# Two and three PSUM banks, in place of three and two, in a pair of small-head attentions

## What was changed

The two numbers of banks change places. The scores then use banks 0 and 1, the transposed scores banks 2, 3 and 4. The instructions, their operands' shapes and their order on each engine stay the same; a score waits for the maximum of two steps ago (three before), a transposed score for the exponential of three steps ago (two before).

```diff
             NG, LAG = B * 4, 32
-            S1, S2 = 3, 2
+            S1, S2 = 2, 3
             ROWS = 9 * HD
```

## The program it belongs to

```python
q = (x @ Wq + bq).reshape(B, T, 16, 8); k = ...; v = ...
scores = jnp.einsum('bqhd,bkhd->bhqk', q, k) * 8 ** -0.5
# layer 1: scores = where(causal, scores, min)
probs = softmax(scores, axis=-1)
attn = jnp.einsum('bhqk,bkhd->bqhd', probs, v).reshape(B, T, 128) @ Wo
```

## Where the time went without the edit

| what | us |
|---|---|
| median of 3 runs (lowest, highest) | 1842.9 (1842.49, 1845.44) |
| the profiled execution: its span | 1843.4 |
| TensorE matmul busy, whole span | 1655.9 (90%) |
| VectorE busy, whole span | 1271.8 (69%) |
| ScalarE busy, whole span | 949.5 (52%) |
| TensorE, VectorE, ScalarE busy in 780 to 830 us (first attention) | 47.79, 42.75, 33.71 |
| TensorE, VectorE, ScalarE busy in 1520 to 1580 us (causal attention) | 58.62, 47.35, 36.51 |

### Its profile

One profiled execution on the slowest core, in us unless ns is written; L12 is line 12 of the kernel. 1 busy time (PEld: TensorE's weight loads), 2 busy tenths in 40 slices (PEclk: granted clock), 3 DMA queues, 4 the chain that ended last, 5 costly groups with the idle time before them and its releaser, 6 DMA issues.

```text
span 1843.4 us, 24924 instructions
## 1 busy us (share of the span) xinstructions
PE 1655.9 (90%) x8074; PEld 739.2 (40%) x8074; DVE 1271.8 (69%) x2994; ACT 949.5 (52%) x2053; POOL 303.2 (16%) x465
## 2 busy tenths in 40 slices
PE   7899999999999989999899988444898899999998
PEld 3355445545544432222244332222543355444443
DVE  7676676767657768888565679999666677762423
ACT  3566556656645516666634566333235366664333
POOL 1000000000001021121177200000000222114443
PEclk9999999999999989999999999677799799999999
DMA  4000000000000221230000000000100512100000
GB/s 193 1 1 1 1 1 1 2 1 1 1 1 18 58 56 26 73 116 2 1 0 1 0 1 1 1 1 1 69 1 4 148 48 77 31 2 1 1 0 23
DMA packets 19806, 44.36 MB, mean 24 GB/s; under 512 B 3872, under 2 KB 13024, under 8 KB 18912
## 3 DMA queue, kind: packets, MB, share of 16 engines
q1 hardware_dynamic: 19200, 42.39, 7.7%
q10 hardware_dynamic: 480, 0.39, 0.1%
HBM read 32.74 MB, written 9.44 MB: 23 GB/s over the span
## 4 chain that ended last, share of the span: by engine, by line
PE 76%; DVE 16%; ACT 4%; issue 3%; POOL 1%; DMA 0%; ACTq 0%; POOLq 0%; SPq 0%; DVEq 0%
PE ps L675 8%; PE ps L639 8%; PE ps L653 6%; PE ps L1226 6%; PE ps L1264 5%; PE ps L1112 5%; PE ps L1697 3%; PE ps L596 3%; PE ps L1698 3%; PE ps L1612 3%; PE ps L1596 3%; PE ps L1705 3%; DVE arena L2062 2%; PE ps L684 2%; PE ps L628 2%
## 5 line engine op out<-in xcount | busy, mean ns | idle before, releaser
L1390 DVE TENSOR_REDUCE stat<-ps 128x1 f32<-128x512 f32 (+3 forms) x512 | 279.4, 582 | 86.2 <-PE ps L1116 42.6
L1321 ACT ACTIVATE arena<-ps 128x512 f32<-128x512 f32 (+3 forms) x512 | 247.0, 515 | 154.6 <-PE ps L1264 83.3
L826 DVE TENSOR_REDUCE stat<-ps 128x1 f32<-128x544 f32 x256 | 173.5, 720 | 162.8 <-PE ps L639 162.8
L777 ACT ACTIVATE arena<-ps,stat 128x544 f32<-128x544 f32 x256 | 180.7, 711 | 202.6 <-DVE stat L826 202.6
L1264 PE MATMUL ps<-arena 75*128 75x512 bf16 (+1 forms) x480 | 163.3, 344 | 11.6 <-ACT arena L1321 9.5
L1112 PE MATMUL ps<-arena 72*128 72x128 bf16 (+1 forms) x480 | 163.0, 348 | 8.1 <-DVE stat L1390 8.0
L675 PE MATMUL ps<-arena 128*64 128x512 f32 (+1 forms) x640 | 159.2, 609 | 4.7 <-DVE arena L845 3.4
L639 PE MATMUL ps<-arena 64*128 64x272 f32 x1024 | 152.0, 415 | 5.1 <-ACT arena L777 4.3
L785 ACT COPY arena<-ps 128x512 f32<-128x512 f32 x256 | 137.4, 594 | 16.4 <-PE ps L653 16.4
L653 PEld LDWEIGHTS ps<-wA_sb,arena 128*128 128x128 f32 x1024 | 115.9, 142 | 70.1 <-issue 68.9
L653 PE MATMUL ps<-wA_sb,arena 128*128 128x128 f32 x1024 | 139.2, 280 | 0.0
(11 more groups left out here) (391 smaller groups left out, 2781.4 us busy)
## 6 DMA issues: line engine op xcount, KB each, us to landing
arena<-b_parts SPq DMA_DIRECT2D x180, 96.0 KB
b_parts<-arena SPq DMA_DIRECT2D x64, 128.0 KB, 1.9
reg<-wM_dram SPq DMA_DIRECT2D x1, 3072.0 KB, 10.1
reg<-wB_dram SPq DMA_DIRECT2D x1, 2048.0 KB, 11.3
reg<-wM_dram SPq DMA_DIRECT2D x1, 2048.0 KB, 16.0
reg<-wD_dram SPq DMA_DIRECT2D x1, 1817.0 KB, 9.5
wF_sb<-wF_dram SPq DMA_DIRECT2D x1, 1476.0 KB, 19.3
reg<-b_parts SPq DMA_DIRECT2D x12, 96.0 KB
```

The lines of the kernel that those rows point to most:

```text
L777: e.activation(prob_of(P, r).rearrange("p (a k) -> p a k", a=2), score_banks(r), ACT.Exp, bias=x_neg[:, at_:at_ + 1], accum_out=x_sums[:, ...
L826: e.tensor_reduce(x_neg[:, n % 4:n % 4 + 1], score_banks(r), AX.XY, ALU.max, negate=True).then_inc(sem("max_done"), 1)
L1321: e.activation(p_t[:, m % 8, q0:T], ps[:, S1 + m % S2, q0:T], ACT.Exp).then_inc(exp_done, 1)
L1390: e.tensor_reduce(nm[:, G % 2, u // 4, u % 4:u % 4 + 1], ps[:, step % S1, 0:keys(u)], AX.X, ALU.max, negate=True).then_inc(max_done, 1)
```

## Timing with the edit

Change in run time: +1.5%.

| | before | after |
|---|---|---|
| median, us (lowest to highest) | 1844.17 (1842.49 to 1847.52) | 1872.89 (1868.6 to 1875.05) |
| ratio, 95% interval | | 1.0148 [1.0136, 1.0161] |
| span of the profiled execution, us | 1843.4 | 1866.7 |

The kernel is 1.5% slower, about 27 us by the ratio (28.7 by the medians), where 13 to 14 us were forecast.

What follows compares the result with a forecast made beforehand. In-order TensorE was taken to be bound by waits for free banks: about 12 us from the fours plus 6 us from the raw product, less 4 us in the causal attention, about +14 us, so 1857 us, between 1838 and 1874.

Steps and rivals of the forecast that it cites:

- TensorE issues in order and so stands between two consumers: Both attentions: TensorE stops at whichever bank is not free; the change gives the exponential a third bank, taken from the maximum.
- 3.14 us for four plain steps before: First attention before the change: the fourth transposed score needs the second exponential, 1.84 us, then 0.23 and 1.07.
- 3.34 after: First attention after the change: the fourth score needs the second maximum, 1.81 us, then 0.23, 0.23 and 1.07.
- 18 us in the first attention: First attention: 0.2 us more in each of 64 fours, about 12 us, plus 6 us from turning the raw product.
- 6 us more from the raw product's transposition on VectorE: First attention: once in 16 steps, 0.71 us; three banks absorbed it, with two about half shows, 6 us.
- the sum: Whole kernel: the terms of both attentions add up to about +14 us, predicted 1857 us; slower 0.68.
- took 4 us back in the causal attention: Causal attention: shorter maxima and some lost waits for the exponential give 4 us back.
- The way to the other side: First attention: two banks never hold a score, four steps take 2.91 us, 15 us back, 1828 us; faster 0.22.

## Afterwards

### Why the prediction had the direction and missed the size

The main cause: with two banks a score can't be issued before the maximum of two scores earlier is done, and a maximum over 512 keys takes 0.62 us in a run, longer than the 0.44 us in which TensorE issues one step, a score and a transposed score. Four plain steps, from one value pass to the next, went from 3.10 to 3.31 us; with the maximum over half the keys the same change took them from 3.10 to 2.88 us. TensorE's wait for the exponential before its transposed scores, which the change was bound to remove, did go: in 150 us of the first attention from 32.9 to 1.6 us; its wait for the maximum rose from 23.9 to 62.7 us. An exponential is nearly as long, 0.54 us in a run. What makes the maximum's wait the dearer one is the order of issue, as read from one plain four of each trace: before, the fourth transposed score was held until 1.78 us after the first score, with only the value pass behind it; after, the fourth score is held until 1.77 us, and the fourth transposed score comes 0.23 us behind it, ahead of the value pass.

Point by point:

- That TensorE issues in order and so stands between two consumers, VectorE's maximum and ScalarE's exponential, and that a bank given to the exponential is taken from the maximum: right. With two banks for each of the two kinds of scores, four plain steps take 3.31 us too, so the scores' bank alone sets them, and the kernel takes 1879.96 us.
- 3.14 us for four plain steps before, with the fourth transposed score held by the second exponential, and 3.34 after, with the fourth score held by the second maximum, worked out from five durations: right, measured 3.10 and 3.31. A matmul of 512 columns takes 0.38 to 0.39 us in these fours, at a granted clock of 1.00. The Trainium skill, "TensorE: Matmul & The Clock Gate", section "Single matmul latency", gives about (398 + N) / 2.4 ns at the full clock for a single bf16 matmul of N columns on the full array, 379 ns for 512 by an estimate from it. The trace agrees, here with 72 and 75 of the 128 rows.
- 18 us in the first attention, as 0.2 us in each of 64 fours (the four steps from one value pass to the next) and 6 us more from the raw product's transposition on VectorE: its value phase, from its first value pass to its last, lost 17.6 us, but that the two agree is luck. The rates held: 0.21 us in a plain four, and where the transposition stands alone its four went from 3.27 to 3.91 us, 0.43 on top of that, where 0.36 was forecast. But only 25 of 63 fours are plain (+5.2 us). The 13 fours with the transposition lost 6.7, 13 with other extra work 5.0, and 4.5 went in three fours at the lower clock, which the forecast didn't have. The last nine, which have no scores and were charged 0.2 each, gave 3.8 back, since there only the exponential's banks count.
- The step that failed is the sum: it had no term for the warm-up, from an attention's first score to its first value pass, and took 4 us back in the causal attention. In the 32 steps ahead of the first transposed score, scores go out in bursts of three to five. Three banks took a burst of three without a wait, the third 0.43 us after the first; two hold the third until 1.17 us after the first. The warm-ups went from 42.3 to 48.4 us and from 30.4 to 34.4 us, 10.1 us in all, part of both at the lower clock: the mean granted clock went from 0.88 to 0.82 and from 0.76 to 0.69. The causal value phase gained 1.7 us, not 4. With the change in the causal attention alone, the kernel took 1.0024 [1.0008, 1.0040] times as long as before, so that attention loses a little in all.
- Added up, both attentions take 26.0 us longer in the two traces, near the 27 us by the ratio; the forecast was 14. The 12 us between them are the warm-ups' 10.1 and the 2.3 that the causal value phase didn't give, less 0.4 in the first value phase.
- The way to the other side, that no score is held and four steps take 2.91 us: it is what two and three banks did with the maximum over half the keys, 2.88 us. Its condition, a short maximum, didn't hold in this kernel.

What stays open in part is how much of the warm-ups' 10.1 us is clock. With two banks for each kind of scores they took 46.2 us at a granted clock of 0.89 and 32.7 us at 0.81, no lower a clock than before the change, so 3.9 and 2.3 us came without a lower clock. The other 3.9 us of the change came with one. These are single traces, and no run held the clock alone.

### What to carry to other kernels

When two consumers share a set of buffers behind one in-order producer, work out for each the distance in time between the buffer's use and its reuse, burst by burst, and give the odd buffer to the one whose chain would end the burst later. Count what the producer has still to issue behind the buffer that is held: here both waits ended at the same point of the burst, and the one matmul left behind the score made the loss. How long TensorE is seen to wait for each today doesn't tell, since the waits change with the number of banks: 32.9 us for the exponential and 23.9 us for the maximum pointed the wrong way. Then look beyond the steady state: a stage that feeds only one of the consumers goes by that one's banks alone, and here the two warm-ups made 10 of 26 us. A wait that is removed is a gain only if the next one on the same engine ends earlier.

### What the runs showed of the hardware

After extra waits the clock fell. In the first attention's value phase the granted clock was 1.00 throughout before. After the change it was 0.83 on average from 780 to 800 us and 0.91 from 840 to 860 us. Windows of 20 us in the kernel after (busy us by engine, granted clock, DMA share, GB/s):

```profile
760.00:780.00 20.00, 18.17 (x89) 4.87 (x88) 15.92 (x27) 12.42 (x23) 1.60 (x6) 1.00 0.28 62
780.00:800.00 20.00, 18.35 (x78) 4.58 (x82) 14.04 (x24) 10.48 (x20) 4.84 (x9) 0.83 0.02 8
```

And its timeline around the fall:

```profile
780.80 0.10 PEld L1112 LDWEIGHTS ps<-arena 72*128 72x128 bf16 x1 [1.67 <-DVE stat L1390]
...
782.52 0.61 PE L1112 MATMUL ps<-arena 72*128 72x512 bf16 x1
...
783.35 0.63 PE L1112 MATMUL ps<-arena 72*128 72x512 bf16 x1
```

VectorE had two extra operations between its maxima, the next score's weight load stood idle for 1.67 us, and from 782.5 us on matmuls took 0.61 to 0.63 us in place of 0.38: the lower of the clock's two levels, 1.2 in place of 2.4 GHz. TensorE still counts as busy for 92% of the window (18.35 of 20 us), so the busy share doesn't show such a fall; the granted clock and the matmuls' durations do. The three fours at the lower clock took 13.8 us, 3.9 more than three plain ones of this kernel.

The same two operations and the same idle time came twice more: the clock fell again behind the second, at 847 us, but not behind the third, at 909 us, so this wait alone doesn't decide it. A fall also stands in one execution that had three banks for the scores in its first attention, behind a wait of 4.1 us for a DMA (0.68 from 820 to 840 us).
